# Second biases of the experts: gathered and added by GpSimd per token, in place of a product of dense gates with the biases

## What was changed

The dense gates go: VectorE no longer makes them, TensorE no longer turns them, ScalarE no longer copies them, they are no longer stored and loaded, and `mix` no longer multiplies them with the biases. Instead VectorE keeps the numbers of the three chosen experts of each token (`choice_of`), and GpSimd gathers the rows of Be2 by them, twelve gathers per image, adds them to the gathered expert outputs and then scales the sum by the gates. `combine` is unrolled, takes the images in the order 0, 2, 1, 3, ... 7, gathers before it waits for the end of the image before, and for images 2 to 7 begins its additions once the queries of the image's last pair are ready (line `q_ready`).

```diff
-        gates_dram = nc.dram_tensor("gates_by_expert", [B, E, S], F32)
...
+        expert_b = sb("expert_b", [P, QT, TOP], I32)
+        choice_of = sb("choice_of", [P, NT, TOP], I32)
+        biases = part_of_arena(12, TOP).rearrange("p (t k d) -> p t k d", t=QT, k=TOP)
...
-        GATES_AT = {(0, 1): 0, **{(hp, 7): hp for hp in range(1, 7)}, (7, 1): 7}
-        assert sorted(GATES_AT.values()) == list(range(B))
+        COMBINED = (0, EARLY, 1, *range(EARLY + 1, B))
+        assert sorted(COMBINED) == list(range(B)) and EARLY == 2
...
-                sp.dma_start(gatesT[:, :], gates_dram[bass.ds(i, 1)].rearrange("a e s -> e (a s)")).then_inc(gates_loaded, 16)
-
-            def store_gates(first, end):
-                for c in range(first, end):
-                    sp.wait_ge(gates_copied, c + 1)
-                    sp.dma_start(gates_dram[c], gates_pro[c % 2]).then_inc(gates_stored[c % 2], 16)
-                for c in range(2):
-                    sp.wait_ge(gates_stored[c], 16 * len(range(c, end, 2)))
...
                 sp.wait_ge(shared_stored[a], 16 * B // 2)
-            store_gates(0, 1)
+            sp.wait_ge(choices_kept, 1)
             load_sums(0)
             load_tokens(2)
-            store_gates(1, B)
             load_sums(1)
...
-            def combine(i, early):
-
-                adds = TOP + early
-                done = adds * i if early else adds * i + EARLY
-                pool.wait_ge(rest_ready, cnt(i))
+            def combine(j, i, added):
+
+                early = i < EARLY
+                of = slice(i * QT, (i + 1) * QT)
+                pool.wait_ge(rest_ready, cnt(j))
                 cleared()
-                pool.dma_start(xr[:, :, :], xn_dram[bass.ds(i * QT, QT)].rearrange("t p d -> p t d")).then_inc(x_reloaded, 16)
-                pool.dma_start(xin[:, :, :], x[bass.ds(i, 1)].rearrange("a (t p) d -> p (a t) d", p=P)).then_inc(x_reloaded, 16)
-                g.tensor_copy(slot_b[:, :, :], slot_of[:, bass.ds(i * QT, QT), :]).then_inc(picks_copied, 1)
-                g.tensor_copy(gate_b[:, :, :], gate_of[:, bass.ds(i * QT, QT), :]).then_inc(picks_copied, 1)
-                pool.wait_ge(picks_copied, cnt(2 * i + 2))
+                pool.dma_start(xr[:, :, :], xn_dram[of].rearrange("t p d -> p t d")).then_inc(x_reloaded, 16)
+                pool.dma_start(xin[:, :, :], x[i].rearrange("(t p) d -> p t d", p=P)).then_inc(x_reloaded, 16)
+                g.tensor_copy(slot_b[:, :, :], slot_of[:, of, :]).then_inc(picks_copied, 1)
+                g.tensor_copy(expert_b[:, :, :], choice_of[:, of, :]).then_inc(picks_copied, 1)
+                g.tensor_copy(gate_b[:, :, :], gate_of[:, of, :]).then_inc(picks_copied, 1)
+                pool.wait_ge(picks_copied, cnt(3 * (j + 1)))
                 cleared()
                 for t in range(QT):
                     for k in range(TOP):
                         g.indirect_dma_start(out=picked[:, t, k, :], out_offset=None, in_=expert_dram[:, :],
                                              in_offset=bass.IndirectOffsetOnAxis(ap=slot_b[:, t, k:k + 1], axis=0)).then_inc(picks_loaded, 16)
-                pool.wait_ge(x_reloaded, 16 * (2 * i + 2))
-                pool.wait_ge(o_ready, cnt(i))
+                if j == 0:
+                    pool.wait_ge(we_ready, cnt(GROUPS))
+                    pool.wait_ge(last_we_ready, cnt(GROUPS))
+                for t in range(QT):
+                    for k in range(TOP):
+                        g.indirect_dma_start(out=biases[:, t, k, :], out_offset=None, in_=Be2[:, :],
+                                             in_offset=bass.IndirectOffsetOnAxis(ap=expert_b[:, t, k:k + 1], axis=0)).then_inc(biases_loaded, 16)
+                pool.wait_ge(x_reloaded, 16 * 2 * (j + 1))
+                if j and COMBINED[j - 1] < EARLY:
+                    pool.wait_ge(early_stored, 16 * len([c for c in COMBINED[:j] if c < EARLY]))
+                if j and COMBINED[j - 1] >= EARLY:
+                    pool.wait_ge(o_ready, cnt(COMBINED[j - 1] + 1))
+                if i >= EARLY:
+                    pool.wait_ge(q_ready, cnt(2 * (HP * i + 8)))
                 g.tensor_tensor(rest[:, :, :], xr[:, :, :], xin[:, :, :], ALU.add).then_inc(rest_added, 1)
-                pool.wait_ge(picks_loaded, 16 * QT * TOP * (i + 1))
+                pool.wait_ge(picks_loaded, 16 * QT * TOP * (j + 1))
+                pool.wait_ge(biases_loaded, 16 * QT * TOP * (j + 1))
+                g.tensor_tensor(picked[:, :, :, :], picked[:, :, :, :], biases, ALU.add).then_inc(picks_biased, 1)
+                pool.wait_ge(picks_biased, j + 1)
                 g.tensor_tensor(picked[:, :, :, :], picked[:, :, :, :], gate_b[:, :, :].unsqueeze(3).broadcast_to([P, QT, TOP, D]),
                                 ALU.mult).then_inc(picks_scaled, 1)
-                pool.wait_ge(picks_scaled, cnt(i + 1))
+                pool.wait_ge(picks_scaled, cnt(j + 1))
                 for k in range(TOP):
-                    pool.wait_ge(rest_added, cnt(done + k + 1))
+                    added += 1
+                    pool.wait_ge(rest_added, cnt(added))
                     g.tensor_tensor(rest[:, :, :], rest[:, :, :], picked[:, :, k, :], ALU.add)\
                         .then_inc(rest_ready if k == TOP - 1 and not early else rest_added, 1)
                 if early:
-                    pool.wait_ge(rest_added, cnt(done + TOP + 1))
-                    g.tensor_tensor(rest[:, :, :], rest[:, :, :], held[:, bass.ds(i, 1), :, :].rearrange("p a t d -> p (a t) d"), ALU.add)\
-                        .then_inc(rest_ready, 1)
-
-            with pool.Fori(0, EARLY) as i:
-                combine(i, True)
-                pool.wait_ge(rest_ready, cnt(i + 1))
-                cleared()
-                pool.dma_start(out[bass.ds(i, 1)].rearrange("a (t p) d -> p (a t) d", p=P), rest[:, :, :]).then_inc(early_stored, 16)
-                pool.wait_ge(early_stored, 16 * (i + 1))
-                cleared()
-            with pool.Fori(EARLY, B) as i:
-                combine(i, False)
+                    added += 1
+                    pool.wait_ge(rest_added, cnt(added))
+                    g.tensor_tensor(rest[:, :, :], rest[:, :, :], held[:, i, :, :], ALU.add).then_inc(rest_ready, 1)
+                    pool.wait_ge(rest_ready, cnt(j + 1))
+                    cleared()
+                    pool.dma_start(out[i].rearrange("(t p) d -> p t d", p=P), rest[:, :, :]).then_inc(early_stored, 16)
+                return added
+
+            added = 0
+            for j, i in enumerate(COMBINED):
+                added = combine(j, i, added)
+            pool.wait_ge(early_stored, 16 * EARLY)
...
-                    dve.wait_ge(rest_ready, cnt(i + 1))
+                    dve.wait_ge(rest_ready, cnt(COMBINED.index(i) + 1))
...
-            def keep_chosen():
-                settle(w.tensor_tensor(logits, logits, chosen, ALU.mult))
-
-            def divide_gates():
-                w.tensor_tensor(logits, logits, f["rden"][:, :].unsqueeze(2).broadcast_to([P, NT, E]), ALU.mult).then_inc(dense_ready, 1)
-
...
                 if (hp, k) == (1, 6):
+                    w.tensor_copy(choice_of[:, :, :], top8_at[:, :, 0:TOP]).then_inc(choices_kept, 1)
                     shift_logits()
...
-                if (hp, k) == (6, 6):
-                    keep_chosen()
                 if (hp, k) == (7, 0):
                     read_map()
-                if (hp, k) == (7, 4):
-                    divide_gates()
 
...
-            def copy_gates(c):
-                act.wait_ge(gates_turned, c + 1)
-                if c >= 2:
-                    act.wait_ge(gates_stored[c % 2], 16 * (c // 2))
-                a_.copy(gates_pro[c % 2], proj_bank[1][0:E, :]).then_inc(gates_copied, 1)
...
-                    if early and not first and divmod(m - 1, PAIR) in GATES_AT:
-                        copy_gates(GATES_AT[divmod(m - 1, PAIR)])
...
                     pe.wait_ge(o_ready, cnt(i))
-                if hp == (HP - 3 if i == B - 1 else HP - 1):
-                    pe.wait_ge(gates_loaded, dma(i + 1))
-                    T.matmul(att_bank[:, :], be2_sb[:, :], gatesT[:, :], start=False, stop=False)
                 T.matmul(att_bank[:, :], wo[:, hp, :], ctxT[:, hp % 2, :], start=hp == 0, stop=hp == HP - 1).then_inc(mixed, 1)
...
-            def turn_gates(i, c, p, k):
-                if k == 7:
-                    pe.wait_ge(k_ready, cnt(2 * (p + 2)))
-                else:
-                    pe.wait_ge(v_ready, cnt(V_COUNT * i + (V_BEFORE if c == 0 else V_COUNT)))
-                    pe.wait_ge(k_ready, cnt(2 * (p + 1)))
-                    pe.wait_ge(gates_copied, c)
-                pe.wait_ge(dense_ready, 1)
-                for t in range(QT):
-                    last = T.transpose(proj_bank[1][0:E, t * P:(t + 1) * P], logits[:, c * QT + t, :], ident[:, :])
-                last.then_inc(gates_turned, 1)
...
```

(17 more changed lines are left out.)

## The program it belongs to

```python
shared = gelu(xn @ ws1 + bs1) @ ws2 + bs2
aff = softmax(xn @ Wr + br)
vals, idx = top_k(aff, 3)
gates = sum(one_hot(idx, 31) * vals[..., None], axis=-2)
for each expert (W1, B1, W2, B2) and its column g of the gates:
    routed += g[..., None] * (gelu(xn @ W1 + B1) @ W2 + B2)
out = x + attention(xn) + shared + routed + xn
```

## Where the time went without the edit

| what | value |
|---|---|
| time before, median of 3 runs | 1138.38 us (1135.88 to 1140.77) |
| profiled execution: own time, span | 1137.31 us, 1135.6 us |
| TensorE (PE) busy | 1096.4 us, 97% |
| ScalarE (ACT) busy | 873.3 us, 77% |
| VectorE (DVE) busy | 866.5 us, 76% |
| GpSimd (POOL) busy | 312.1 us, 27% |
| the chain that ended last | TensorE 85%, VectorE 7%, issue 4%, DMA 2%, ScalarE 2% |
| granted clock of TensorE, mean | 0.99 |

### Profiler output for the unedited kernel

How to read it: one execution, slowest core, us unless ns; L and a number is a source line. 1 busy time by engine, 2 the same in 40 slices (tenths; PEclk the granted TensorE clock), 3 DMA queues, 4 the chain that set the end, 5 groups by cost and what they waited for, 6 DMA issues and landing times.

```text
span 1135.6 us, 22605 instructions
## 1 busy us (share of the span) xinstructions
PE 1096.4 (97%) x7029; PEld 790.1 (70%) x7029; DVE 866.5 (76%) x2705; ACT 873.3 (77%) x2024; POOL 312.1 (27%) x354
## 2 busy tenths in 40 slices
PE   6989999999899999999999999999999999999998
PEld 3666666777689967666677767776777776677765
DVE  6798887777645588877877787777777777778774
ACT  4776777788756688777888778887888778887885
POOL 4210067775011166770600042002400070002000
PEclk7999999999999999999999999999999999999999
DMA  6790012223257722110200010001100020000000
GB/s 207 242 409 37 1 47 81 71 73 143 84 163 220 201 60 56 50 49 6 68 10 1 1 54 25 1 2 30 48 1 1 21 58 1 1 1 22 1 1 10
DMA packets 67715, 72.71 MB, mean 64 GB/s; under 512 B 6482, under 2 KB 55409, under 8 KB 67473
## 3 DMA queue, kind: packets, MB, share of 16 engines
q1 hardware_dynamic: 38000, 37.68, 10.4%
q0 software_dynamic: 8224, 19.41, 5.7%
q10 hardware_dynamic: 21376, 14.21, 4.0%
HBM read 41.34 MB, written 29.93 MB: 63 GB/s over the span
## 4 chain that ended last, share of the span: by engine, by line
PE 85%; DVE 7%; issue 4%; DMA 2%; ACT 2%; DVEq 0%; ACTq 0%; SPq 0%
PE bank L1165 20%; PE bank L1145 18%; PE bank L1236 9%; PE bank L1235 9%; PE bank L1176 5%; PE bank L1059 4%; PE bank L1061 4%; PE bank L1060 4%; PE bank L1314 3%; PE bank L1152 2%; PE bank L1322 2%; DVE ctxT L533 2%; PE bank L1305 1%; PE bank L1175 1%; DVE arena L689 1%
## 5 line engine op out<-in xcount | busy, mean ns | idle before, releaser
L892 ACT ACTIVATE arena<-arena,zmin 128x512 f32<-128x512 f32 x512 | 371.4, 725 | 134.3 <-DVE zmin L689 129.5
L689 DVE CUSTOM_DVE_ANT_0 arena<-bank,strip 128x512 f32<-128x512 f32 x512 | 351.1, 688 | 114.6 <-issue 104.2
L867 ACT COPY arena<-bank 128x512 f32<-128x512 f32 x512 | 294.3, 576 | 63.9 <-PE bank L1145 60.5
L1145 PEld LDWEIGHTS bank<-mirror,arena 128*128 128x128 f32 x2048 | 241.8, 140 | 112.2 <-issue 34.3
L1145 PE MATMUL bank<-mirror,arena 128*128 128x128 f32 x2048 | 314.5, 276 | 5.2 <-ACT arena L867 5.1
L1165 PE MATMUL bank<-arena 128*64 128x256 f32 x2048 | 249.1, 385 | 1.8 <-DVE arena L556 1.8
L1235 PE MATMUL bank<-keys,q_high 128*128 128x512 f32 x512 | 247.8, 484 | 1.2 <-DVE zmin L689 1.1
L1165 PEld LDWEIGHTS bank<-arena 128*64 128x64 f32 x2048 | 136.0, 136 | 103.8 <-issue 44.8
L1236 PE MATMUL bank<-keys,q_low 128*128 128x512 f32 x512 | 203.0, 396 | 0.0
L461 POOL TENSOR_TENSOR xin_rest<-xr,xin_rest 128x512 f32<-128x512 f32 x8 | 10.3, 1282 | 410.0 <-DVE o L549 410.0
L1235 PEld LDWEIGHTS bank<-keys,q_high 128*128 128x128 f32 x512 | 97.1, 190 | 25.0 <-issue 16.2
(11 more groups left out here) (186 smaller groups left out, 1344.9 us busy)
## 6 DMA issues: line engine op xcount, KB each, us to landing
expert_slots<-picked SPq DMA_DIRECT2D x16, 512.0 KB, 12.7
picked<-expert_slots SPq DMA_DIRECT2D x32, 256.0 KB, 3.2
expert_outputs<-arena ACTq DMA_DIRECT2D x32, 256.0 KB, 3.6
strip<-bias_by_position SPq DMA_DIRECT2D x16, 448.0 KB, 6.0
xr<-normalised POOLq DMA_DIRECT2D x12, 256.0 KB, 3.4
arena<-in_expert_rows_dram ACTq DMA_DIRECT2D x1, 2698.5 KB, 11.2
arena<-_attn_hidden_states_dram SPq DMA_DIRECT2D x8, 256.0 KB, 5.2
normalised<-arena SPq DMA_DIRECT2D x2, 1024.0 KB, 6.7
```

What stands on the lines that cost most here:

```text
L689: w.tensor_tensor_reduce(out=probs[:, m % RING, :], in0=score_bank[m % 2][:, :], in1=strip[:, u, (QT - 1 - qt) * P:(QT - 1 - qt) * P + S], ...
L867: a_.copy(pT[:, half % 2, a, :, m % 2 * P:(m % 2 + 1) * P], turn_bank[m % 2][:, :].rearrange("p (k q) -> p k q", k=QT)).then_inc(pT_ready, 1)
L892: a_.activation(tile, tile, ACT.Exp, bias=zmin[:, k:k + 1], scale=-1.0, accum_out=psums[:, parity, qt, a:a + 1]).then_inc(exped, 1)
L1145: last = T.transpose(turn_bank[m % 2][:, kt * P:(kt + 1) * P], probs[:, m % RING, kt * P:(kt + 1) * P], mirror[:, :])
```

## Timing with the edit

Run time went down by 1.7%.

The kernel after takes 1118.42 us (median of 4 runs, 1116.8 to 1120.37), against 1137.13 us of the kernel before beside it: a ratio of 0.9832, 95% interval 0.9801 to 0.9863, or 18.7 us less.

What follows compares the result with a forecast made beforehand. TensorE was taken to bound the attention loop. Product 8.4, turning 3.5 and gate wait 1.0 made 12.9 us, none given back by GpSimd: 1138.4 - 12.9 = 1125.5, predicted as 1126 us, range 1120 to 1132.5.

Steps and rivals of the forecast that it cites:

- GpSimd's sharing with VectorE costs TensorE little: Attention loop: where GpSimd adds today, TensorE stays busy 8.95 of 9 us, so GpSimd's work gives back none.
- That TensorE bounds the loop: Attention loop: TensorE is busy 119.66 of 120 us, so what leaves its queue shortens the time.
- The product, 8 x 1.05 = 8.4 us: Dense gates times second biases, once per image on TensorE: removal saves 1.05 us each, 8.4 us in all.
- The turning of the gates, eight times 0.44 us, 3.5 us in all: Four gate transposes on TensorE, done eight times: removal saves 0.44 us each time, 3.5 us in all.
- The wait for the load of the first gates, 1.0 us: Store and load back of the first gates: TensorE sat idle only 1.0 us of 10, and that goes.
- No term for the new order and the wait for the queries: GpSimd's additions, moved behind the seventh of eight head pairs and needed over 30 us on, got no gain in the sum.
- The way to the other side: Eight new GpSimd sums of 2.77 us hold up VectorE, TensorE waits: 22 us against 13, 1148 us; slower by over 0.5%: 0.04.

## Review

### Why the prediction was right in direction and too small

The kernel gained 18.7 us (1137.1 to 1118.4); the prediction expected 12.9 and a time of 1120 us at the least. The step that failed is that GpSimd's sharing with VectorE costs TensorE little: it was read at one place where it did, and so the move of GpSimd's additions stood in the sum at nothing. That move alone gave 5.9 us. Besides, the terms for the product and for the turning of the gates were too small.

Four parts make up the gain: the product of the gates with the biases, which left TensorE's queue (10 us); the turning of the gates (6 us, most of it in the two pairs where TensorE stalled); the new place of GpSimd's additions, away from VectorE's casts (5.5 us); and the wait for the load of the first gates (1 us). GpSimd's new work gives back 2 us. Measured from the first score matmul to the end, taking out the product gave 10.1 us, putting the turning back into the kernel after cost 6.1, the move alone gave 5.9 and taking out GpSimd's new work 1.8: 10.1 + 6.1 + 5.9 - 1.8 = 20.3 us of the 20.6 that the two traces differ by there. The remaining distance to 18.7 was not followed up; ahead of that stretch lies the prologue, whose length varied from 46.6 to 52.3 us between the eight traces.

- **That TensorE bounds the loop, so that what leaves its queue shortens the time: right.** With the product alone removed the kernel took 1127.3 us, against 1137.3.
- **The product, 8 x 1.05 = 8.4 us: right mechanism, size too small.** The term was read from the product's own piece of the chain. The matmul behind it also ran slower beside it, 1.05 us instead of 0.86; without the product its pair is 1.26 us shorter in images 3 to 7, and 8 x 1.26 = 10.1.
- **The turning of the gates, eight times 0.44 us, 3.5 us in all: wrong in kind and size.** With the making, turning and copying of the dense gates put back alone, the kernel after took 1124.8 us, 6.1 us more by the traces. Five of the six turnings at the end of a pair cost 0.1 us each. The two in a pair's second score tile occupy the bank of the key projection until ScalarE has copied them, and TensorE idles 1.4 us each time: the first pair of image 1 goes from 15.34 to 17.46 us, the last one with the experts' phase from 101.66 to 104.10. The 0.44 us of the chain did not show that; TensorE's wait list of the kernel before did, with one such wait in each of the two pairs (engine and line waited, releaser: us, times, longest):

```profile
PE bank L1059 <- issue: 1.4, 1, 1.4
```

- **The wait for the load of the first gates, 1.0 us: right.** The store and the load back take 10 us on the chain, but TensorE waited for them only 1.0 us. The second pair of image 1 took 17.72 us in the kernel before and 15.44 with the turning alone put back into the kernel after; of these 2.3 us the product is 1.26 and the wait the other 1.0. In the sum of the single parts it does not appear by itself, because it was shorter in two of the kernels, 0.6 us in the one without the product and 0.5 in the one with the move alone.
- **No term for the new order and the wait for the queries: the largest miss.** The sum took the move of GpSimd's additions as neutral. The kernel before with nothing but this move took 1131.4 us, 5.9 us less, 5.5 of them in image 2. In the kernel before, the combining of image 2 falls on VectorE's four casts of the queries in that image's seventh pair; three of them take 1.40 to 1.45 us instead of 0.42, TensorE runs dry, and that pair takes 19.2 us instead of 15. Its granted clock fell behind that too, but the fall is not needed: with the additions of the kernel after begun early enough to fall on those casts, three images lost the same 4 us at a clock of 1.00. Over six images this made 26 us more than the kernel after: it took 1144.8 us, slower than the kernel before. The evidence stood in the busy times of the kernel before: TensorE 119.7 of 120 us in later images, but only 115.8 of 120 between 400 and 520 us (the stretch, its length, then the busy times of TensorE, weight loads, VectorE, ScalarE and GpSimd, the granted clock, and the DMA's share and GB/s):

```profile
400.00:520.00 120.00, 115.78 (x721) 81.88 (x721) 96.74 (x281) 95.44 (x219) 82.51 (x83) 0.99 0.18 49
```

- **That GpSimd's sharing costs little: right only for the place it was read at.** The prediction looked at 9 us of a later image in which GpSimd added before, TensorE busy for 8.95 of them; no cast of the queries lies there. The new gathers and sums cost 1.8 us, all in images 2 and 3, where the combining of images 0 and 1 runs, which is not held behind the queries. In images 4 to 7, where they run behind the casts, they cost nothing, though the sum takes 3.48 us and not 2.77.
- **The way to the other side, GpSimd holding up VectorE for 22 us:** the mechanism exists, as the kernel with its additions begun earlier shows (the 26 us), but the wait for the queries avoids it.

The Trainium skill, SBUF — State Buffer, section "Who interferes with whom", says that VectorE's copies and casts in a two-port mode and GpSimd exclude each other for whole instructions, and that a VectorE instruction with at most one SBUF input outside those modes does not contend. The traces agree: casts from SBUF to SBUF took up to 2.40 us beside a GpSimd scaling of 2.76 us, while VectorE's operation on the scores, which reads one input from PSUM and one from SBUF, kept its 0.69 us beside the additions.

What stays open: why the same kind of collision in an eighth pair cost only 0.1 us. With the additions of the kernel after begun 3.6 us later, one cast of four was held up for a microsecond and the kernel took 1118.7 us. Three held casts in the fifth pair of image 2 of the kernel before, 2.3 us together, cost 1.0 us. The seventh pair also turns the next image's tokens, but in image 7 there are none to turn, and there the earlier additions lengthened it by the same 4.0 us, in part at a lower clock (a mean of 0.83 over 10 us). How the loss grows with the casts that are held was not measured further.

### What to carry to other kernels

Where GpSimd works beside VectorE, look in the timeline for VectorE's SBUF to SBUF copies and casts inside the additions, and place the additions between them: here the same additions cost nothing in images 4 to 7 behind the casts, and 26 us over images 2 to 7 on top of them. Price a removed instruction by the step of the loop it stands in, not by its own piece of the chain: the neighbour may get faster, and a bank it holds until another engine has copied it may cost more than the instruction. A stretch in which the bound engine is less busy than in its neighbours is a loss to be explained before a sum is made.

### What the runs showed of the hardware

- A cast of 64x512 from SBUF to SBUF, 0.42 us by itself, ended 0.28 to 0.29 us after the GpSimd scaling or addition that was running when it was issued. That holds for each of the 49 casts of over a microsecond in the eight traces: they took 1.25 to 1.51 us, and 2.39 to 2.41 beside a scaling of 2.76 us. The profile shows the hold-up as a longer cast and not as a wait before it.
- The granted clock of TensorE fell to its lower level in some stretches in which it had run dry: in the kernel before its mean was 1.00 between 491 and 496 us, in which TensorE was busy for 3.89 of 5 us, and 0.75 in the 5 us after. It did not in others: with GpSimd's additions begun early enough to fall on the casts of the seventh pairs, TensorE was busy for 3.67 and then 3.35 of 5 us in image 3, and the clock stayed at 1.00.
- The two passes of an f32 matmul of 128x128 by 128x512 took 0.86 us of the chain behind turnings, and 1.05 us behind the product of 31 partitions, itself 1.05 us.
